# Two gated cross-attention layers on one core: the work between the two attentions is reordered

## The edit

Bias terms are added to the tokens ahead of the products (`bias_ahead`), so that the residual is one operation. The two layer norms behind the feed-forward become one, with variance v(1+eps)+eps^2 in place of v+eps and a second pass. The context load for batch 0 of the second attention waits for batch 6 of the first instead of batch 7. The turning of X0 and X1 and their high and low halves move into batch 7 of the first attention, X2 ahead of the projection; the turning of the rounded weights moves behind it, and its copies go from VectorE to ScalarE. ScalarE takes the copies of the latent keys too, and normalises batch 1's context in two halves around the hidden layer. GpSimd's first two key additions wait for the normalised tokens. PE does the first scores ahead of the latent keys, and the key products stand at other places between the steps.

```diff
...
+                step(dve.tensor_scalar(var[0:112, 0:T], mv[0:112, :, 1], 1.0 + EPS if twice else 1.0,
+                                       EPS * EPS if twice else EPS, ALU.mult, ALU.add), f"var{k}")
...
-            def residual(bank, bias, gate):
-                v = bank[0:112, :].rearrange("p (t d) -> p t d", t=T)
-                t3 = tmp[0:112, :].rearrange("p (t d) -> p t d", t=T)
-                step(dve.tensor_tensor(t3, v, on_tokens(rows[0:112, bias, :]), ALU.add))
-                step(dve.scalar_tensor_tensor(out=tok[:], in0=t3, scalar=tg[0:112, gate:gate + 1], in1=tok[:],
-                                              op0=ALU.mult, op1=ALU.add))
+            def bias_ahead(bias, gate):
+                step(dve.scalar_tensor_tensor(out=tok[:], in0=on_tokens(rows[0:112, bias, :]),
+                                              scalar=tg[0:112, gate:gate + 1], in1=tok[:], op0=ALU.mult, op1=ALU.add))
+            def residual(bank, gate):
+                step(dve.scalar_tensor_tensor(out=tok[:], in0=bank[0:112, :].rearrange("p (t d) -> p t d", t=T),
+                                              scalar=tg[0:112, gate:gate + 1], in1=tok[:], op0=ALU.mult, op1=ALU.add))
...
+            bias_ahead(0, 0)
             dve.wait_ge(wb_in, 6 * SEG)
...
             for w in range(2):
                 round_clip(raw[:, w, :], amax[:, 4 + w:5 + w], -1.0, 1.0)
+                x_lo_c(Batch(0, 0), w)
...
-            dve.wait_ge(pe_part, part["w3t"])
-            step(dve.tensor_copy(w1t[:], max_bank[0]))
-            step(dve.tensor_copy(w2t[:].rearrange("p f d -> p (f d)"), max_bank[1]))
-            step(dve.tensor_copy(w3t[:], misc[:, 0:D]))
-            step(dve.tensor_copy(ws_row[:], misc[:, D:2 * D]), "w_turned")
-            dve.wait_ge(row_in, 13 * SEG)
-            dve.wait_ge(gates_done, 1)
             dve.wait_ge(pe_part, part["proj0"])
-            residual(banks[:, 4, :], 0, 0)
+            residual(banks[:, 4, :], 0)
             norm_tokens(1, tok, "nrm1")
-            for j in range(NJ):
-                x_lo_c(first, j)
+            x_lo_c(first, 2)
             dve.wait_ge(pe_part, part["tok1"])
             step(dve.tensor_copy(nrm_t[:], banks[:, 5, 0:448]), "nrm_t1")
             dve.wait_ge(rope_in, 2 * SEG)
-            for j in range(NJ):
+            for j in range(2):
                 rotate_c(first, 0, j)
+            bias_ahead(1, 2)
+            rotate_c(first, 0, 2)
             for j in range(2):
                 rotate_c(first, 1, j)
             dve.wait_ge(pe_part, part["ffn0"])
-            residual(banks[:, 4, :], 1, 2)
-            norm_tokens(2, tok)
-            norm_tokens(3, nrm, "nrm2")
+            residual(banks[:, 4, :], 2)
+            norm_tokens(2, tok, "nrm2", twice=True)
+            rotate_c(first, 1, 2)
             dve.wait_ge(pe_part, part["tok2"])
             step(dve.tensor_scalar(nrm_t[:], banks[:, 5, 0:448], cols[:, 9:10], cols[:, 10:11], ALU.mult, ALU.add),
                  "nrm_t2")
             step(dve.tensor_copy(lat_split[0], nrm_t[:]))
             step(dve.tensor_tensor(lat_split[1], nrm_t[:], lat_split[0], ALU.subtract), "lat_split")
-            rotate_c(first, 1, 2)
-            rotate_c(first, 2, 0)
-            for a in range(NP1):
-                dve.wait_ge(pe_part, part[f"kl_{a}"])
-                tick(dve.tensor_copy(kl[:, a, :], hid_bank[a][:, 0:448]), f"kl_{a}")
-            for j in range(1, NJ):
+            for j in range(2):
                 rotate_c(first, 2, j)
             max_c(first, 0)
+            rotate_c(first, 2, 2)
             for j in range(NJ):
                 rotate_c(first, 3, j)
...
-            sp.wait_ge(st_step, 4 * B)
             sp.wait_ge(misc_free, len(START) + len(USES) * (B - 3) + USES.index("T2") + 1)
             for b in (first, second):
+                sp.wait_ge(st_step, 4 * (B - 1 + b.n))
                 for p in (slice(0, 112), slice(112, KP)):
                     sp.dma_start(ctx_nat[b.s][p], ctx_dram[b.n][p]).then_inc(ctx_c[b.s], SEG)
...
+            swap_halves(first, 1)
             sp.wait_ge(lat_norm, 2)
...
                              nrm[Q * s:Q * s + Q, :, :]).then_inc(lat_in, SEG)
-            for a in range(1, NP1):
+            for a in range(2, NP1):
                 swap_halves(first, a)
...
+            powers(2, T)
+            pool.wait_ge(vec, at_vec["nrm2"])
             add_c(first, 0)
-            powers(2, T)
-            powers(3, T)
+            add_c(first, 1)
             pool.wait_ge(pe_part, part["tok2"])
             pool.tensor_tensor(nrm[:], nrm[:], on_tokens(rows[0:112, 4, :]), ALU.mult).then_inc(lat_norm, 1)
...
+            def prep_c(b, what):
+                j = int(what[-1])
+                if b.first and what in ("X0", "X1"):
+                    pe.wait_ge(xhat_first, CJ * (j + 1))
...
+                        prep_c(Batch(0, 0), f"X{c // 4 - 1}")
...
             mm.then_inc(pe_part, 1)
-            pe.wait_ge(vec, at_vec["w_turned"])
-            for j in range(NJ):
-                prep_c(first, f"X{j}")
+            pe.wait_ge(vec, at_vec["wq"])
+            for w in range(2):
+                for t in range(NF):
+                    mm = pe.transpose(banks[:, 6 + w, t * D:(t + 1) * D], raw[:, w, t * D:(t + 1) * D], ident[:])
+                mm.then_inc(pe_part, 1)
+            pe.transpose(misc[:, 0:D], raw[:, 2, 0:D], ident[:])
+            pe.matmul(misc[:, D:2 * D], ones[:], raw[:, 2, D:2 * D], start=True, stop=True).then_inc(pe_part, 1)
+            for what in ("K00", "K01"):
+                prep_c(first, what)
             transpose_tokens(banks[:, 5, :], 1).then_inc(pe_part, 1)
-            prep_c(first, "K00")
-            prep_c(first, "K01")
+            pe.wait_ge(turned, 4)
             pe.wait_ge(vec, at_vec["nrm_t1"])
             for f in range(NF):
                 pe.matmul(hid_bank[f][:, 0:448], w1t[:, f * D:(f + 1) * D], nrm_t[:],
                           start=True, stop=True).then_inc(pe_part, 1)
-            for what in ("K02", "K10", "K11"):
-                prep_c(first, what)
+            prep_c(first, "K02")
             for f in range(NF):
                 pe.wait_ge(b_act, f + 1)
                 for t in range(T):
                     mm = pe.matmul(banks[0:112, 4, t * D:(t + 1) * D], hid[:, f, t * 112:(t + 1) * 112],
                                    w2t[:, f, :], start=(t == 0 and f == 0), stop=(f == NF - 1),
                                    skip_group_check=True)
-            mm.then_inc(pe_part, 1)
+                if f == NF - 1:
+                    mm.then_inc(pe_part, 1)
+                elif f:
+                    prep_c(first, f"K1{f - 1}")
+            prep_c(first, "K12")
             transpose_tokens(banks[:, 5, :], 2).then_inc(pe_part, 1)
-            prep_c(first, "K12")
-            prep_c(first, "K20")
             pe.wait_ge(vec, at_vec["nrm_t2"])
             pe.wait_ge(wb_in, 6 * SEG)
             for a in range(NP1):
                 pe.matmul(hid_bank[a][:, 0:448], w1q_sb[:, a * D:(a + 1) * D], nrm_t[:],
                           start=True, stop=True).then_inc(pe_part, 1)
-            pe.wait_ge(vec, at_vec["lat_split"])
-            for a in range(NP1):
-                pe.wait_ge(b_act, NF + a + 1)
-                for n, (w, v) in enumerate(((wk_hi, 0), (wk_hi, 1), (wk_lo, 0))):
-                    mm = pe.matmul(hid_bank[a][:, 0:448], w[:, a * D:(a + 1) * D], lat_split[v],
-                                   start=(n == 0), stop=(n == 2))
-                mm.then_inc(pe_part, 1)
-            for what in ("K21", "K22"):
+            for what in ("K20", "K21"):
                 prep_c(first, what)
+            def latent_keys():
+                pe.wait_ge(vec, at_vec["lat_split"])
+                for a in range(NP1):
+                    pe.wait_ge(b_act, NF + NP1 + max(0, a - 1))
+                    for n, (w, v) in enumerate(((wk_hi, 0), (wk_hi, 1), (wk_lo, 0))):
+                        mm = pe.matmul(kl_bank[a][:, 0:448], w[:, a * D:(a + 1) * D], lat_split[v],
+                                       start=(n == 0), stop=(n == 2))
+                    mm.then_inc(pe_part, 1)
...
+            pe.wait_ge(b_act, NF + NP1)
             scores_c(first, 0)
-            for j in range(NJ):
+            latent_keys()
+            for j in range(1, NJ):
                 prep_c(first, f"K3{j}")
...
-            for j in range(NJ):
-                x_c(first, j)
-            xhat_c(Batch(0, 1), range(NC))
+            x_c(first, 2)
+            act.wait_ge(pe_part, part["w3t"])
+            act.activation(w1t[:], banks[:, 6, :], ACT.Copy).then_inc(turned, 1)
+            act.activation(w2t[:].rearrange("p f d -> p (f d)"), banks[:, 7, :], ACT.Copy).then_inc(turned, 1)
+            act.activation(w3t[:], misc[:, 0:D], ACT.Copy).then_inc(turned, 1)
+            act.activation(ws_row[:], misc[:, D:2 * D], ACT.Copy).then_inc(turned, 1)
+            xhat_c(Batch(0, 1), range(NC // 2))
```

(117 more changed lines are left out.)

## What the kernel has to compute

```python
x = x + tanh(g_xattn[0]) * attention_16_heads_of_8(ln(x), ctx, Wq, Wk, Wv, Wo, biases)
x = x + tanh(g_ffn[0])   * (relu(ln(x) @ Wq1.T + b1) @ Wq2.T + b2)       # W1, W2 rounded to -1, 0, 1
x = x + tanh(g_xattn[1]) * latents_attention(ctx, ln(x), ...)            # 8 heads of 64
x = x + tanh(g_ffn[1])   * quantised_linear(ln(x), weight, bias)

def latents_attention(c, latents, gamma_x, beta_x, gamma_l, beta_l, Wq, Wkv, Wo):
    xn, l = ln(c) * gamma_x + beta_x, ln(latents) * gamma_l + beta_l     # latents are normalised a second time
    q = l @ Wq
    k = concat(rope(xn @ Wk), l @ Wk)                                    # 1500 context keys, 56 latent keys
    v = concat(xn @ Wv, l @ Wv)
    return softmax(q k.T / 8) v @ Wo
```

## Where the time went without the edit

| | before |
|---|---|
| median of 3 runs, us | 666.28 (666.03 to 667.28) |
| the profiled execution's own time, us | 667.6 |
| its span, us | 665.8 |
| PE busy, us | 565.8 (85%) |
| PE weight load busy, us | 355.6 (53%) |
| DVE busy, us | 471.8 (71%) |
| ACT busy, us | 331.3 (50%) |
| POOL busy, us | 368.4 (55%) |
| mean granted PE clock | 0.934 |

### Profiler output for the unedited kernel

One profiled execution on the slowest core, in us unless ns is written; L12 is line 12 of the kernel. 1 busy time (PEld: TensorE's weight loads), 2 busy tenths in 40 slices (PEclk: granted clock), 3 DMA queues, 4 the chain that ended last, 5 costly groups with the idle time before them and its releaser, 6 DMA issues.

```text
span 665.8 us, 11109 instructions
## 1 busy us (share of the span) xinstructions
PE 565.8 (85%) x4197; PEld 355.6 (53%) x4197; DVE 471.8 (71%) x930; ACT 331.3 (50%) x647; POOL 368.4 (55%) x281
## 2 busy tenths in 40 slices
PE   4879999999998998748458998989898998989881
PEld 3426455555545454335224665757575765666551
DVE  3684989898888899486768786858666776854125
ACT  2515565556555554724116766556566565535400
POOL 5024565757665666640466749494776659394200
PEclk9958999999999999788689999989899898989986
DMA  3542513040313201222135443534353452431000
GB/s 116 124 110 63 141 46 89 30 115 12 109 26 92 56 16 28 68 93 47 28 84 145 120 119 76 139 94 115 82 129 93 102 128 50 94 93 47 1 0 14
DMA packets 20358, 52.16 MB, mean 78 GB/s; under 512 B 6151, under 2 KB 10056, under 8 KB 20242
## 3 DMA queue, kind: packets, MB, share of 16 engines
q1 hardware_dynamic: 19872, 51.33, 30.1%
q10 hardware_dynamic: 434, 0.13, 0.1%
HBM read 16.42 MB, written 0.23 MB: 25 GB/s over the span
## 4 chain that ended last, share of the span: by engine, by line
PE 58%; DVE 14%; issue 8%; DMA 7%; POOL 6%; SPq 4%; ACT 2%; POOLq 0%; DVEq 0%
PE banks L1323 10%; PE banks L1226 7%; DMA ctx_nat<-in_ctx 6%; PE banks L1065 6%; PE banks L1309 6%; PE banks L1103 6%; PE banks L1288 5%; POOL arena L915 4%; PE banks L1049 4%; SPq L722 4%; PE banks L1087 3%; DVE arena L587 3%; DVE arena L434 3%; PE banks L1046 3%; PE banks L1333 2%
## 5 line engine op out<-in xcount | busy, mean ns | idle before, releaser
L587 DVE SCALAR_TENSOR_TENSOR arena<-banks,arena 128x500 f32<-128x500 f32 x192 | 129.4, 731 | 40.7 <-POOL arena L915 22.4
L434 DVE TENSOR_REDUCE arena<-banks 112x1 f32<-112x500 f32 x192 | 123.9, 673 | 37.3 <-PE banks L1065 36.2
L915 POOL TENSOR_TENSOR arena<-arena 128x1500 f32<-128x1500 f32 x32 | 99.5, 3109 | 63.7 <-DMA arena<-arena 63.5
L869 POOL TENSOR_TENSOR arena<-arena 125x896 f32<-125x896 f32 x48 | 99.9, 2082 | 38.2 <-ACT arena L1443 36.9
L1530 ACT ACTIVATE arena<-banks 125x448 f32<-125x448 f32 (+1 forms) x112 | 57.8, 516 | 97.6 <-PE banks L1309 95.9
L1323 PE MATMUL banks<-arena 125*128 125x224 f32 x384 | 96.2, 365 | 0.9 <-DVE arena L605 0.9
L1443 ACT ACTIVATE arena<-banks 125x896 f32<-125x896 f32 x96 | 87.7, 913 | 10.0 <-PE banks L1087 9.1
L596 DVE TENSOR_REDUCE arena<-banks 120x2 f32<-120x1500 f32 (+1 forms) x32 | 56.9, 1777 | 37.9 <-PE banks L1288 31.6
L1065 PE MATMUL banks<-arena 96*112 96x500 f16 x192 | 74.5, 423 | 1.9 <-DVE arena L434 1.5
L1226 PE MATMUL banks<-arena,wk_hi 128*128 128x500 f16 x192 | 60.3, 397 | 17.1 <-DVE arena L587 16.7
L1309 PEld LDWEIGHTS banks<-ident,arena 120*125 120x125 f32 (+1 forms) x416 | 59.2, 188 | 25.0 <-issue 9.5
(11 more groups left out here) (187 smaller groups left out, 807.7 us busy)
## 6 DMA issues: line engine op xcount, KB each, us to landing
arena<-arena SPq DMA_DIRECT2D x128, 187.5 KB, 3.3
arena<-arena SPq DMA_DIRECT2D x96, 93.8 KB, 2.1
ctx_nat<-in_ctx SPq DMA_DIRECT2D x8, 672.0 KB
ctx_nat<-in_ctx SPq DMA_DIRECT2D x5, 750.0 KB
arena<-in_ctx SPq DMA_DIRECT2D x2, 750.0 KB
ctx_nat<-in_ctx SPq DMA_DIRECT2D x3, 250.0 KB
arena<-arena SPq DMA_DIRECT2D x2, 375.0 KB, 9.5
arena<-in_cos SPq DMA_DIRECT2D x1, 750.0 KB, 4.1
```

The source lines that it names most:

```text
L434: dve.tensor_reduce(max3[0:112, k // 3, k % 3:k % 3 + 1], bank[0:112, 0:NB], AX.X, ALU.max)\
L587: ins = dve.scalar_tensor_tensor(out=to, in0=bank, scalar=kb[:, a:a + 1], in1=table_j[:, cols_j], op0=ALU.add, op1=ALU.mult)
L869: pool.tensor_tensor(psum[0:KP], pt[0][0:KP] if k == 1 else psum[0:KP], pt[c % RING_P][0:KP], ALU.add).then_inc(pooled, 1)
L915: pool.tensor_tensor(kr[b.s][:, a, 0:S], kr[b.s][:, a, 0:S], us[a % 2], ALU.add)\
```

## On the chip

New time over old: 0.9771, so faster.

| | before | after |
|---|---|---|
| median, us (runs) | 666.78 (4) | 651.70 (4) |
| lowest to highest, us | 666.03 to 668.56 | 649.31 to 654.19 |
| ratio after to before, 95% interval | | 0.9771 (0.9745 to 0.9797) |
| span of the profiled execution, us | 665.8 | 652.4 |
| mean granted PE clock | 0.934 | 0.938 |

The kernel became 2.3% faster: 15.1 us by the medians. The traced execution of the kernel after is the slowest of its four, so the spans of the two traces differ by only 13.4 us. The busy times hardly differ: no engine lost more than 6.4 us of work. What went is mostly waiting, and it can be placed.

What follows compares the result with a forecast made beforehand. It took a chain of small dependent steps between the two attentions, not any engine's total, to bound the kernel. Its terms summed to 13.7 us, less some 0.7 at the loop's start: 13 us, so 653 us, range 647 to 660.

Steps and rivals of the forecast that it cites:

- The steps behind the feed-forward lose 6.2 us: Behind the feed-forward: bias addition (0.70), stretched variance step (1.7 counted of 1.88) and second normalisation (3.85) go, 6.2 us.
- The first scores then follow after about 10.5 us: After the normalised tokens: two key additions wait for the normalisation and the second head pair's swap, about 10.5 us.
- From the normalised tokens to the end of the fourth key addition another 2.5 us goes: Second attention's batch 0: counted through to the fourth key addition, ending at 357.83 before, another 2.5 us goes.
- its strongest case against itself: Late additions and keys 2, 3 queue swaps, loop starts later, batch 7 grows: 668 us; chance of slower 0.03.
- The tail of batch 7 gains 1.3 us: First attention's batch 7: earlier context load gives 2.9 us, about 1.6 charged back for moved copies and operations, 1.3 left.
- The hidden layer starts 4.6 us earlier, 1.3 of it from the tail; splitting the second layer gives 0.4 more: Feed-forward: weight copies and two thirds of context turning leave; start 4.6 us earlier including 1.3; second-layer split adds 0.4.
- The loop starts earlier by what the chain loses, and some 0.7 us may be lost there: Steady loop behind the chain: starts earlier by the chain's loss, its own work unchanged; some 0.7 us may be lost.

## Looking back

### Why the prediction was right

The main cause of the gain is that VectorE and GpSimd need less time from the end of the first feed-forward layer to the first scores of the second attention: 14.92 us instead of 25.61, which is 10.7 of the 13.4 us between the two traces. Three parts of the change make most of it: one normalisation of the tokens instead of two; GpSimd's first key addition behind that normalisation instead of in the middle of it; and one rotation (VectorE's multiplication of a block of keys by cosine and sine) ahead of the steps that split the tokens instead of behind them. With these three put back together, and the rest of the change kept, that stretch took 24.65 us and the kernel 663.31 us. That is 0.9953 of the time before, where the whole change gives 0.9771 (651.70 against 666.78 us).

The forecast of 653 us had this mechanism: a chain of small dependent steps, and behind it a loop that starts earlier by what the chain loses. That its sum met the traces so closely is luck in part, because misses in its terms cancelled. Its steps, one by one:

- **The steps behind the feed-forward lose 6.2 us** (the bias addition, a variance step slowed beside a GpSimd addition, the whole second normalisation). Right: 6.29 us. Two of the three parts were tried alone. The second normalisation put back alone made the tokens 3.84 us later, where its rows in the trace before gave 3.85. GpSimd's first key addition put back ahead of its power (the step of the normalisation that GpSimd does) made them 2.9 us later. There VectorE's variance step, 0.17 us long, took 3.00 and ended with the addition; but GpSimd's power stood behind the same addition in GpSimd's list, so that the slowed step is only one of two waits that end together. In the trace before it was the same: the addition ended at 318.76 us, the variance step at 318.78, and the power started at 318.86. The Trainium skill, page "SBUF — State Buffer", section "SBUF: two separate sides", says that the port pair which VectorE and GpSimd share is an exclusive lock, "not a bandwidth split", and that of two instructions that need it the one that starts first has it "for the whole instruction". The trace agrees for the variance step: 312.80 and 312.78 us. Not every VectorE step is held so: four statistics steps beside the addition took 0.87 us in the trace before, as long as without it in the trace after.
- **The first scores then follow after about 10.5 us.** Right: 10.35. They wait for the second key addition, that for the swap of halves, that for one rotation. With this rotation put back behind the splitting of the tokens the scores started 4.3 us later.
- **From the normalised tokens to the end of the fourth key addition another 2.5 us goes.** Mis-sized: 4.5 us. The first scores alone came 4.4 us earlier, counted from the tokens, and the forecast gave no row for keeping part of this back; only its strongest case against itself named swaps that queue behind the scores. No such queue showed: the stretch from the scores to the end of the fourth addition stayed as it was, 18.07 us against 18.14, and took 17.3 to 18.8 in four other runs with the same steps there.
- **The tail of batch 7 gains 1.3 us** (2.9 from the earlier context load, less 1.6 for the work moved there; the tail runs from GpSimd's power in the last batch of the first attention to that attention's last row of results). Mis-sized in the pair of traces: 0.1 us. The two sums that make the term were near: the early load is worth 2.57 us, shown by taking it back alone, and VectorE's list, from its copy ahead of the rounding of the weights to the start of the last normalisation of the first attention, grew by 1.28 us (10.79 to 12.07); moving one of its two new steps out gave 1.3 us back. The rest lies in one stretch of batch 7, from ScalarE's first normalised chunk to that copy of VectorE, and its length goes with PE's granted clock from run to run: 8.77 us at a mean clock of 0.61 in the kernel after, 7.62 at 0.78 in a run of the same code, 7.68 at 0.69 before. The windows of the kernel before, of the kernel after, and of the run with the rotation put back, which has the same code there (stretch, its length, busy us and instructions of PE, its weight loads, DVE, ACT and POOL, granted PE clock, DMA share, GB/s):

```profile
269.50:277.18 7.68, 6.33 (x69) 3.47 (x70) 0.00 (x0) 6.65 (x11) 5.78 (x3) 0.69 0.18 46
```

```profile
267.31:276.08 8.77, 7.43 (x69) 3.91 (x70) 5.86 (x6) 6.65 (x11) 6.54 (x3) 0.61 0.04 10
```

```profile
264.43:272.05 7.62, 6.28 (x69) 3.46 (x70) 5.86 (x5) 6.65 (x11) 5.96 (x3) 0.78 0.04 11
```

  Five traces with this code took 26.87, 26.87, 26.81, 25.94 and 25.73 us for the whole tail, against 26.99 in the only trace before. So the tail gains 0.1 us in three of them and 1.1 or 1.3 in the other two: whether the term was mis-sized or met depends on the run.
- **The hidden layer starts 4.6 us earlier, 1.3 of it from the tail; splitting the second layer gives 0.4 more** (the hidden layer is the first product of the feed-forward, eight matmuls). The start was right: 3.9 us earlier, counted from the first attention's last row, where 3.3 were forecast. No run took back the copies or the turning that were moved out of this stretch, so which of them gave it is not shown. From the last hidden product to the end of the feed-forward it took 6.09 us against 6.45, near the 0.4 forecast for the splitting. But the eight hidden products themselves took 1.9 us longer, so that the stretch from the last row to the end of the feed-forward gave 2.35 us where 3.7 were forecast. They took 5.44 us at a granted clock of 0.55, where they had taken 3.55 us at 0.86. The windows, first of before, then of after (columns as above):

```profile
304.08:307.63 3.55, 3.55 (x10) 1.62 (x9) 1.57 (x3) 3.55 (x9) 0.00 (x0) 0.86 0.00 0
```

```profile
300.36:305.80 5.44, 5.44 (x8) 2.59 (x9) 3.22 (x5) 1.85 (x3) 0.00 (x0) 0.55 0.01 3
```

- **The loop starts earlier by what the chain loses, and some 0.7 us may be lost there.** The first half was right. No loss showed: the loop and the end together took 307.52 us against 307.97, and 307.4 to 309.8 in the traces of the variants.

So in the pair of traces the terms were 0.1, 2.35, 6.3 and 4.5 us where 1.3, 3.7, 6.2 and 2.5 were forecast. The 13.7 us of that sum lay near the 13.2 us that the traces show up to the loop, because two terms fell short by 2.5 us together and one ran over by 2.0: that is the luck. By the medians the kernel gained 15.1 us; the 1.7 us beyond the traces is within what identical code spreads.

### What to carry to other kernels

Where a stretch is a chain of short dependent steps, its gain can be read from the rows of the chain: a step that goes gives its whole length up to the next step that waits for something else too. The second normalisation gave 3.8 of its 3.85 us. Ask of each transfer which small step feeds it, and put that step first in its engine's list. Work that is moved into "free" time of another stage lands on an in-order list there: count which of the lists sets the end of that stage. Here two steps put between VectorE's roundings made its list 1.28 us longer. A short step that takes ten times its usual time is to be read beside what the other engine does in the same instant; ask too whether the next step would have waited for that engine anyway.

### What was not expected of the hardware

- Identical code took different times: in the kernel after and the four variants that change nothing ahead of the second residual, GpSimd's power in batch 7 started between 260.71 and 263.99 us. The difference builds up over the batches: the same power of the kernel after and of the earliest variant started at 85.26 and 84.33 us, at 177.09 and 174.87, at 238.48 and 235.20. That is as large as single effects here, so a run was read by stretches and not by its end alone. Why it varies stays open.
- Within batch 7 one stretch of identical code took 7.62 and 7.83 us at a mean granted clock of 0.78 in two runs, and 8.70 to 8.77 at 0.61 in three.
